# A graph layer with an edge stage and a node stage: order of the first columns, gathers and slot scatters

### What does this kernel compute?

```python
x: (50000, 512) f32;  src, dst: (12500,) int32, dst sorted;  w: (512, 1024) f32

h = relu(layernorm(x))                                  # no scale, no shift
summed = segment_sum(h[src], dst, num_segments=50000)
deg = segment_sum(ones, dst, num_segments=50000)
mean = summed / maximum(deg, 1)[:, None]
out = x + relu(concatenate([h, mean], axis=-1) @ w.T)
```

### Which lines change?

The slot list's last 80 entries are cleared from one row of SBUF and no longer from one column. The source row `sf_row` is made, turned and written to `edge_cols` ahead of the target row, through a semaphore step of its own. The gathers of tiles 0 to 5 take their indices straight from `edge_cols`, once the source column stands there; the one copy of all six tiles' columns to `edge_idx` is gone. The loop of copy, gather and scatter now starts with tile 6, each tile's columns copied to `edge_idx` beforehand, and the scatters of tiles 0 to 5 are issued behind the whole loop, from `edge_cols`.

```diff
--- before.py
+++ after.py
@@ -399,7 +399,7 @@
             pool.wait_ge(none_set, 1)
             pool.dma_start(slot_dram[0:TN * P, :].rearrange("(p t) a -> p (t a)", t=TN),
                            none_yet[:, 0:TN]).then_inc(slots_cleared, 16)
-            pool.dma_start(slot_dram[TN * P:N, :], none_yet[0:NTAIL, 0:1]).then_inc(slots_cleared, 16)
+            pool.dma_start(slot_dram[TN * P:N, :].rearrange("n a -> a n"), none_yet[0:1, 0:NTAIL]).then_inc(slots_cleared, 16)
 
 
             pool.wait_ge(flag_set, 1)
@@ -451,55 +451,52 @@
             nc.gpsimd.memset(sort_cols[:, :], 0).then_inc(edges_sorted, 1)
 
 
-            pool.wait_ge(cols_set, 2)
+            def gather_edges(k, column):
+                pool.indirect_dma_start(xe[:, k, :], None, x, bass.IndirectOffsetOnAxis(column, 0),
+                                        bounds_check=N - 1, oob_is_err=False).then_inc(e_gathered[k], 16)
+
+            def scatter_slots(k, rows, slot):
+                pool.indirect_dma_start(slot_dram, bass.IndirectOffsetOnAxis(rows, 0), slot, None, bounds_check=N - 1,
+                                        oob_is_err=False).then_inc(e_slotted[k], 16)
+
+            pool.wait_ge(cols_set, 1)
+            for k in range(EB):
+                gather_edges(k, edge_cols[:, k, 0:1])
 
             def copy_edge_cols(it, k):
 
-                if not e_inside(it, k) or (is_first(it) and k < EB):
-                    return
+                early = is_first(it) and k < EB
                 it, k = later((it, k), EB, 0)
-
-                pool.wait_ge(e_slotted[k], it * 16)
-                pool.wait_ge(e_gathered[k], it * 16)
-
-                pool.wait_ge(e_idx_set, (it - 1) * EB + k + 1)
+                if early:
+
+                    pool.wait_ge(cols_set, 2)
+                else:
+
+                    pool.wait_ge(e_slotted[k], it * 16)
+                    pool.wait_ge(e_gathered[k], it * 16 + 16)
+                if not (early and k == 0):
+
+                    pool.wait_ge(e_idx_set, it * EB + k)
                 nc.gpsimd.tensor_copy(edge_idx[:, k, :].rearrange("p (a c) -> p a c", a=1),
-                                      edge_cols[:, bass.ds(it * EB + k, 1), :]).then_inc(e_idx_set, 1)
-
-            def gather_edges(k):
-                pool.indirect_dma_start(xe[:, k, :], None, x, bass.IndirectOffsetOnAxis(edge_idx[:, k, 0:1], 0),
-                                        bounds_check=N - 1, oob_is_err=False).then_inc(e_gathered[k], 16)
-
-            def scatter_slots(k):
-                pool.indirect_dma_start(slot_dram, bass.IndirectOffsetOnAxis(edge_idx[:, k, 1:2], 0),
-                                        edge_idx[:, k, 2:3], None, bounds_check=N - 1,
-                                        oob_is_err=False).then_inc(e_slotted[k], 16)
+                                      edge_cols[:, bass.ds(it * EB + k + EB, 1), :]).then_inc(e_idx_set, 1)
 
             def edge_transfers(it, k):
 
-                if is_first(it):
-
-                    scatter_slots(k)
-                    if k == EB - 1:
-                        copy_edge_cols(1, 0)
-                    return
-
-                pool.wait_ge(e_h, it * EB + (k - EB + 1))
-                if e_inside(it, k + 1):
+                pool.wait_ge(e_h, it * EB + k + 1)
+                if e_inside(it, k + EB + 1):
                     copy_edge_cols(it, k + 1)
                 else:
-                    pool.wait_ge(e_idx_set, (it - 1) * EB + k + 2)
-                gather_edges(k)
-                scatter_slots(k)
-
-
-            nc.gpsimd.tensor_copy(edge_idx[:, :, :], edge_cols[:, 0:EB, :]).then_inc(e_idx_set, 1)
-            pool.wait_ge(e_idx_set, 1)
+                    pool.wait_ge(e_idx_set, it * EB + k + 1)
+                gather_edges(k, edge_idx[:, k, 0:1])
+                if is_first(it) and k == 0:
+                    pool.wait_ge(slots_cleared, 32)
+                scatter_slots(k, edge_idx[:, k, 1:2], edge_idx[:, k, 2:3])
+
+            copy_edge_cols(0, 0)
+            loop(pool, TE - EB, EB, edge_transfers, 1)
+
             for k in range(EB):
-                gather_edges(k)
-
-            pool.wait_ge(slots_cleared, 32)
-            loop(pool, TE, EB, edge_transfers, 1)
+                scatter_slots(k, edge_cols[:, k, 1:2], edge_cols[:, k, 2:3])
 
 
             for r in range(EB):
@@ -788,18 +785,19 @@
             dve.wait_ge(edges_sorted, 1)
             dve.wait_ge(consts_set, 4)
 
+            nc.vector.tensor_copy(sf_row[:, :], s_row[:, :]).then_inc(rows_set, 1)
             then(nc.vector.tensor_tensor(not_last[:, :], d_row, d_next, ALU.is_equal))
             nc.vector.scalar_tensor_tensor(out=scatter_row[:, :], in0=not_last[:, :], scalar=float(NOWHERE),
                                            in1=d_row, op0=ALU.mult, op1=ALU.add).then_inc(rows_set, 1)
-            nc.vector.tensor_copy(sf_row[:, :], s_row[:, :]).then_inc(rows_set, 1)
+            dve.wait_ge(rows_turned, 1)
+            nc.vector.tensor_copy(edge_cols[:, :, 0], ps_h[1][:, 0:TE]).then_inc(cols_set, 1)
 
             then(nc.vector.tensor_tensor(begins[:, :], d_row, d_prev, ALU.not_equal))
             then(nc.vector.tensor_tensor(begins[:, :], begins[:, :], e_row[:, :], ALU.mult))
             nc.vector.memset(begin_row[:, 0:1], 0.0).then_inc(runs_set, 1)
             nc.vector.tensor_tensor_scan(run_begin[:, :], begins[:, :], begins[:, :], 0.0, ALU.max, ALU.max).then_inc(runs_set, 1)
 
-            dve.wait_ge(rows_turned, 1)
-            nc.vector.tensor_copy(edge_cols[:, :, 0], ps_a[0][:, 0:TE]).then_inc(cols_set, 1)
+            dve.wait_ge(rows_turned, 2)
             nc.vector.tensor_copy(edge_cols[:, :, 1], ps_a[0][:, TE:2 * TE]).then_inc(cols_set, 1)
 
             def w_low(n):
@@ -1024,7 +1022,7 @@
             for n in range(2):
                 w_low(n)
 
-            dve.wait_ge(rows_turned, 2)
+            dve.wait_ge(rows_turned, 3)
             nc.vector.tensor_copy(rdeg_col[:, :], ps_a[0][:, 2 * TE:3 * TE]).then_inc(cols_set, 1)
             for k in range(2):
                 e_stats_step(0, k)
@@ -1156,10 +1154,10 @@
             nc.tensor.matmul(ps_h[0][0:1, 0:1], ones[0:TE, 0:1], descents[:, :], start=True, stop=True).then_inc(flag_summed, 1)
 
 
+            pe.wait_ge(rows_set, 1)
+            nc.tensor.transpose(ps_h[1][:, 0:TE], sf_row[:, :], ident[0:TE, 0:TE]).then_inc(rows_turned, 1)
             pe.wait_ge(rows_set, 2)
-            for n, row in enumerate((sf_row, scatter_row)):
-                last = nc.tensor.transpose(ps_a[0][:, n * TE:(n + 1) * TE], row[:, :], ident[0:TE, 0:TE])
-            last.then_inc(rows_turned, 1)
+            nc.tensor.transpose(ps_a[0][:, TE:2 * TE], scatter_row[:, :], ident[0:TE, 0:TE]).then_inc(rows_turned, 1)
 
             pe.wait_ge(runs_set, 2)
             nc.tensor.matmul(ps_a[1][0:1, 0:TE], run_begin[:, P - 1:P], ident[0:TE, 0:TE], start=True, stop=True).then_inc(ends_turned, 1)
```

### What did one profiled run look like?

The page is one execution under the profiler, slowest core; times in us unless marked ns, Lnnn a source line. Parts: engine busy times, 40 slices in busy tenths (PEclk is TensorE's granted clock), DMA queues, the critical chain, the costliest instruction groups (busy, mean ns, idle before and its releaser), DMA issues.

```text
span 1523.5 us, 29435 instructions
## 1 busy us (share of the span) xinstructions
PE 1472.6 (97%) x6660; PEld 1174.5 (77%) x6660; DVE 1341.1 (88%) x3199; ACT 909.1 (60%) x1786; POOL 1159.4 (76%) x1221
## 2 busy tenths in 40 slices
PE   3999999998999999999999999999999999999997
PEld 2788888877888787787777777777777777777785
DVE  5999999987888888888888888888888888888885
ACT  2666666655665566566566566656656656655663
POOL 6777777733787887787888778788888888788886
PEclk9999999999999999999999999999999999999999
DMA  5676776683878877787887887778788788788773
GB/s 143 179 186 186 185 184 179 183 288 133 285 280 286 294 281 286 288 292 278 287 296 275 288 290 284 286 281 297 284 287 291 281 287 291 276 290 292 286 270 129
DMA packets 116510, 390.95 MB, mean 257 GB/s; under 512 B 34848, under 2 KB 35268, under 8 KB 116232
## 3 DMA queue, kind: packets, MB, share of 16 engines
q1 hardware_dynamic: 74056, 341.59, 62.2%
q0 software_dynamic: 42432, 49.12, 13.7%
HBM read 341.71 MB, written 128.39 MB: 309 GB/s over the span
## 4 chain that ended last, share of the span: by engine, by line
issue 28%; PE 27%; ACT 20%; DVE 18%; DMA 3%; DVEq 3%; ACTq 0%; POOL 0%; POOLq 0%; SPq 0%
ACT h_hi L633 11%; PE ps_a L1176 6%; PE ps_a L1177 6%; PE ps_a L1179 6%; DVE a_out L1116 6%; ACT n_turn L598 5%; PE ps_h L1212 2%; PE ps_h L1176 2%; PE ps_h L1179 2%; PE ps_h L1177 2%; ACT n_turn L602 2%; ACT n_sum L600 2%; DVE ps_a L902 1%; DVE n_small L898 1%; DVE ps_a L880 1%
## 5 line engine op out<-in xcount | busy, mean ns | idle before, releaser
L554 POOL TENSOR_TENSOR d_all<-d_all,a_out 128x512 f32<-128x512 f32 x391 | 504.8, 1291 | 159.7 <-ACT a_out L723 142.5
L723 ACT ACTIVATE a_out<-a_out,n_small 128x512 f32<-128x512 f32 x391 | 281.5, 720 | 442.7 <-DVE a_out L1116 442.7
L543 POOL DMA_INDIRECT xe<-edge_rows,node_idx x391 | 397.1, 1016 | 67.7 <-issue 33.0
L1176 PE MATMUL ps_h<-w_hi,h_hi 128*128 128x512 f32 x1044 | 424.5, 407 | 0.0
L1177 PE MATMUL ps_h<-w_lo,h_hi 128*128 128x512 f32 x1044 | 412.9, 395 | 0.0
L936 DVE SCALAR_TENSOR_TENSOR h_lo<-ps_c,h_hi 128x1536 fp32r<-128x1536 f32 x131 | 228.9, 1748 | 68.5 <-ACT h_hi L633 68.5
L1179 PE MATMUL ps_h<-w_hi,h_lo 128*128 128x512 f32 x1044 | 286.5, 396 | 0.0
L1179 PEld LDWEIGHTS ps_h<-w_hi,h_lo 128*128 128x128 f32 x1044 | 196.4, 188 | 48.7
L925 DVE TENSOR_TENSOR ps_c<-x_turned,ps_m 128x1536 f32<-128x1536 f32 x131 | 228.7, 1745 | 2.0 <-issue 2.0
L1177 PEld LDWEIGHTS ps_h<-w_lo,h_hi 128*128 128x128 f32 x1044 | 197.0, 189 | 42.3
L1176 PEld LDWEIGHTS ps_h<-w_hi,h_hi 128*128 128x128 f32 x1044 | 196.8, 188 | 41.1
(11 more groups left out here) (102 smaller groups left out, 1981.0 us busy)
## 6 DMA issues: line engine op xcount, KB each, us to landing
d_all<-x SPq DMA_DIRECT2D x130, 768.0 KB, 4.5
x_turned<-xt SPq DMA_DIRECT2D x130, 768.0 KB
out<-d_all SPq DMA_DIRECT2D x130, 768.0 KB, 3.7
edge_rows<-a_out SPq DMA_DIRECT2D x98, 256.0 KB, 3.9
xe<-edge_rows,node_idx POOLq DMA_INDIRECT x391, 2.8
d_all<-sorted_dst SPq DMA_DIRECT2D x16, 384.0 KB, 4.9
w_rows<-wt SPq DMA_DIRECT2D x2, 1024.0 KB, 14.4
xe<-x,edge_idx POOLq DMA_INDIRECT x98, 4.8
```

What stands on the lines that cost most here:

```text
L543: pool.indirect_dma_start(gathered[0:rows, r, :], None, a_dram, bass.IndirectOffsetOnAxis(node_idx[0:rows, (k // U) % 3, k % U:k % U + 1], 0),
L554: nc.gpsimd.tensor_tensor(place, place, y[0:rows, n_place(k), :], ALU.add).then_inc(n_added, 1)
L723: nc.scalar.activation(y[0:rows, n_place(k), :], y[0:rows, n_place(k), :], ACT.Relu, scale=n_small[0:rows, (k // U) % 3, 4, k % U:k % U + ...
L1176: nc.tensor.matmul(ps[0:rows, :], hi[:, c, 0:rows], w_hi[:, w0 + c, :], start=(c == 0), stop=False)
```

### How long did it take before?

| | |
|---|---|
| time, median of 3 runs | 1522.1 us (1521.43 to 1523.04) |
| profiled execution | 1525.36 us, span 1523.5 us |
| busy: PE, PEld | 97%, 77% of the span |
| busy: DVE, ACT, POOL | 88%, 60%, 76% |
| first gather issued | 13.16 us |
| first product of the edge stage | 28.49 us |
| last gather, last scatter of the edge stage issued | 320.94 us, 322.28 us |
| first gather of the node stage | 362.75 us |
| PE busy, 30 to 40, 40 to 50, 50 to 60 us | 8.15, 9.58, 9.72 us |
| PE busy, 60 to 320 us | all of it |

### What happened to the run time?

The edit hardly moved the run time (-0.22%).

The changed kernel takes 1519.58 us (median of 22 runs, 1517.46 to 1521.87) against 1523.04 us of the kernel before in the same comparison (22 runs, 1520.55 to 1525.15): ratio 0.9978, 95% interval 0.9972 to 0.9983, 2.6 to 4.3 us less. The stated range holds it. The forecast of 0.9 us and "no change beyond 0.2%" was too small: the gain is 3.4 us by the ratio, just beyond that bound, with the bound inside the interval. The profiled execution took 1521.4 us, with a span of 1519.5 us.

What follows compares the result with a forecast made beforehand. The head was taken as bound by VectorE's wait for the seventh gather, the edge stage's end by full DMA engines. Head -1.5 us plus scatters +0.6 us gave about -0.9 us: 1521.2 us, range 1518.8 to 1523.6.

Steps and rivals of the forecast that it cites:

- no change beyond 0.2%: Whole kernel: the likeliest case for the predicted 1521.2 us, about 0.9 us less than before.
- The seventh gather stands behind six scatters; without them it is not waited for: Edge stage head: issued at 30.39 us, it could go near 25 us without the scatters, saving VectorE's 1.6 us wait.
- First gathers that come 1 us sooner give nothing on their own: Edge stage head: first statistics wait for the weight split, so about 1 us sooner gathers alone gain nothing.
- The tail clear in one row is off the path: Clearing the slot list's tail from one row: given no term in the predicted sum.
- The head gives 0.9 to 1.9 us, say 1.5: Edge stage head: TensorE takes over only part of VectorE's gain at once, 0.93 us plus some 0.7 us in small holes.
- The six scatters cost 0.6 us at the end: Edge stage end: six scatters cost 3 us of full DMA engines, perhaps a fifth before a waited-for store: 0.6 us back.
- GpSimd has room for 8 us more there: Edge stage end: GpSimd has 29 us of room before the node stage, so the scatters' 8 us more are hidden.

Runs made afterwards that it cites:

- all but the sooner columns: The changed kernel with both columns made and waited for as before, row clear and moved scatters kept; ratio 0.9984 to the kernel before.

### Why was the prediction right in its range and wrong in its size?

**What set the outcome.** The changed kernel is 3.4 us faster (ratio 0.9978, 0.9972 to 0.9983) since the head of the edge stage is over sooner. In the traces the 20th edge tile is scaled 5.0 us sooner, the 80th still 5.1 us, and the last gather of the stage is issued 5.1 us sooner (315.85 against 320.94 us), of which 2.2 us are lost again before the node stage's first gather. The head was held by two chains that meet at the statistics of the seventh edge tile. GpSimd's chain is source column, six gathers, six scatters, seventh gather. VectorE's is its setup, the split of the weights, and the statistics, scans and low parts of the first tiles. VectorE waited in both places: 2.99 us for the weights and 1.60 us for the seventh tile.

Ending the first wait alone only moves it into the second. With the slot list's tail cleared from one row and nothing else changed, the weights landed 6.7 us after their issue and not 14.4 us, the first product came at 26.69 and not at 28.49 us, and VectorE then waited 4.38 us for the seventh tile and not 1.60: the ratio was 1.0007 (0.9998 to 1.0016), no gain. With the first six scatters moved behind the loop, the clear in a column and the columns in their old order, nobody waited for the seventh tile and the ratio was 0.9989 (0.9980 to 0.9998). With the row clear and the sooner source column, and the scatters left at the head, it was 0.9985 (0.9976 to 0.9994). These last two intervals overlap with the whole change's, and both kernels, like the whole change, also gather the first tiles without the copy of their indices and have the reworked loop, which was never tried alone. So how the 3.4 us split is not settled; that the gain arises in the head, before the 20th tile, and that the row clear alone brings none, is shown.

**TensorE's clock behind the edge stage** adds a part that the forecast did not have. Of the 4.0 us between the two spans, 1.1 us lie behind the first node gather (1160.7 us from there to the end before, 1159.6 after). The mean granted clock from 360 to 380 us was 0.83 before and 0.92 after. In three of the eight profiled executions it was 0.83 (before, the row clear alone, and all but the sooner columns), and the rest of the kernel then took 1160.7 to 1161.0 us; in the other five it was 0.92, and the rest took 1159.0 to 1159.9 us. So this microsecond goes with the clock. It doesn't simply go with the change, as one kernel with the scatters moved is among the three at 0.83.

**"The seventh gather stands behind six scatters; without them it is not waited for": right.** It was issued at 22.12 us and no longer at 30.39 us, and VectorE's wait of 1.60 us for it is gone. In each of the five kernels that had the scatters out of its way, the changed one among them, it was issued between 21.6 and 23.0 us and not waited for.

**"First gathers that come 1 us sooner give nothing on their own": the first step that failed.** I looked only at the first statistics, which stood behind the weight split, and forgot that the first gather also heads the chain that ends in the seventh, the one I had just found to be waited for. The kernel with the row clear, the sooner source column and first gathers that take their indices straight from it, its scatters still ahead of the seventh gather, had a ratio of 0.9985 (0.9976 to 0.9994); the row clear alone had 1.0007 (0.9998 to 1.0016), in another set of runs. The first gather came at 11.59 and not 13.13 us, the seventh at 28.43 and not 31.22 us. About 1.1 us of that last difference is one slow gather of the other execution, and the reworked loop differs as well. Against the whole change the sooner column is not resolved: without it the ratio was 0.9984 (0.9975 to 0.9993).

**"The tail clear in one row is off the path": the second step that failed.** GpSimd issues it in 0.57 us and waits for its end only much later, and there I stopped. But the weights are on their way at the same time. In the three profiled executions with the clear in a column it landed after 10.9 to 14.1 us and the weights after 9.9 to 14.4 us; in the five with a row it was 6.0 to 7.4 and 6.5 to 8.4 us. In the trace of before, VectorE waited 2.99 us for the split of those weights. That the step failed is shown for these waits and for the first product, which came 1.8 us sooner with the row clear alone. It is not shown for the time: that kernel gained nothing (1.0007), and with the clear put back into a column the changed kernel had 0.9988 (0.9979 to 0.9997), which overlaps with the whole change's 0.9978. The long bar "weights, 14.4 us for 1 MB" was in front of me, and I took it for the price of a megabyte. Two stretches of the kernel before (columns as in the other tables: last the granted clock, the DMA engines' share and GB/s) show that it was not:

```profile
4.00:10.00 6.00, 0.19 (x2) 0.11 (x2) 0.84 (x4) 0.00 (x0) 0.32 (x2) 1.00 0.68 224
10.00:14.00 4.00, 1.56 (x6) 0.78 (x6) 3.01 (x13) 0.00 (x0) 1.04 (x2) 1.00 0.03 2
```

From 4 to 10 us the engines moved 224 GB/s, 1.34 MB, and after the change 223 GB/s. That is about what the weights (1.0 MB), the clearing of the list (0.2 MB) and the small loads beside them come to, so by 10 us the bulk of them had gone through in both kernels. From 10 to 14 us they moved 2 GB/s, with both transfers still open. What was late is a small rest, or the notice of it. The Trainium skill, "DMA: Bandwidth & Descriptors", Specifications, gives 512 B as the least size for line rate and says that below it the engine reads, modifies and writes. In this trace the form in 4-byte pieces is the slow one (14.1 us against 6.0 us), but both forms lie below 512 B, the row having 320 B in all, and no run here shows that this is the reason.

**"The head gives 0.9 to 1.9 us, say 1.5": the mis-sized term.** It measured 5.1 us by the last edge gather. The sum took the start of the first product as fixed at 28.49 us and counted only the holes behind it. In fact the first product itself came 3.0 us sooner, a term that I had put at nothing, and the part that I did count, the holes behind it, gave the other 2 us, against 1.5. The row clear alone brought the first product 1.8 us sooner, row clear with sooner gathers 3.6 us; with neither the row clear nor the sooner column it still came 1.1 us sooner, in an execution whose clear in a column landed after 12.4 and not 14.1 us.

**"The six scatters cost 0.6 us at the end": right in kind, probably small in size.** From the last edge gather to the first node gather the trace shows 41.8 us before and 44.0 us after, so 2.2 us. With the six scatters left out altogether it was 40.0 us, ScalarE's waits for edge stores were 3.7 us and not 8.3 us, and TensorE was busy for 17.45 and not 13.32 us between 320 and 340 us. The other traces show the same direction with overlap: these waits were 5.0 to 8.3 us in the kernels with the six scatters at the end and 3.7 to 6.4 us in those without. Over all profiled executions, the four with the scatters at the end needed 44.0, 42.4, 41.9 and 40.8 us for this way, the four without 41.8, 41.3, 40.0 and 39.5 us: means of 42.3 and 40.6 us, so 1.6 us, again with overlap. The timings do not resolve it: 0.9975 (0.9965 to 0.9986) without these scatters at all, 0.9978 (0.9972 to 0.9983) with them. The Trainium skill, "DMA: Bandwidth & Descriptors", Queues, rings and completion order, says that each DMA engine takes turns between the queues that have work for it; longer store waits beside the scatters' queue would fit that, but as the waits overlap (5.0 to 8.3 us with, 3.7 to 6.4 us without), the runs don't settle it.

**"GpSimd has room for 8 us more there": right.** Its next wait, for the last edge store, was 24.1 us long, 29.3 us before.

**The forecast as a whole.** 1521.2 us was 1.6 us above the median, within the range; "likeliest no change beyond 0.2%" was missed by little, since I had put the head's gain too small by 3.6 us and the give-back by 1.6 us in these traces. That the time fell well inside the range is luck in part: the forecast started from 1522.1 us, and in the comparison the kernel before took 1523.04 us. A gain of 3.4 us taken off 1522.1 us gives 1518.7 us, just below the range; the errors of two terms that partly cancel and this shift of 0.9 us brought it inside.

### What carries over to other kernels?

When a start-up stage has several chains that meet, write down for each when it reaches the meeting point, and ask of every part of a change which chain it moves: removing one wait shows the next, and a part that is worth nothing alone (here 1.0007) can still be needed for the whole. A transfer that nobody waits for is not yet off the path: look at what lands late beside it, and at the DMA engines' share in that time, as a large transfer that takes twice its time with the engines idle is being held by something else. Work that is moved out of a latency-bound head into a bandwidth-bound end can be paid there (here some 1.6 us by the traces, not resolved by the timings); check which stores are waited for at its new place.

### What did the runs show of the hardware that was not expected?

A transfer of 320 bytes as 80 pieces of 4 bytes, one from each partition, landed after 10.9, 12.4 and 14.1 us in three executions; from one row the same bytes landed after 6.0 to 7.4 us in five. In all three slow cases the weights that were on their way beside it landed only after GpSimd's next transfer, the first gather, had been issued: issue ended at 12.6, 13.9 and 14.3 us, the split began at 13.08, 14.76 and 17.61 us. The engines moved 2 GB/s from 10 to 14 us in the last of these. The split followed that issue by 0.4, 0.9 and 3.3 us. That the next issue is what sets the stalled transfers free fits the order of these rows, less well the 3.3 us; no run tried it, and the cause stays open. If it holds, sooner first gathers also bring the weights sooner.
